# Attention on one Trainium2 core: places chosen per group, the causal mask on VectorE, x chunks loaded together

## The diff under test

It does four things. `attention_plan` takes its places from a table, `PLACES`, with a set for each phase and in it one for the first, second and last group and for each group number; its assumed costs are changed too (the row of maxima counts 4.5 us where it counted 2.6 us, a switch between kinds of product costs 0.1 us, a stream of wide products is favoured by a small amount). In the first attention phase (`own_mask`) the `tri` product is left out, and VectorE takes the maxima of diagonal tiles by one instruction that adds a mask tile and reduces. The four x chunks of the first batch are loaded into `attn`, free at that time, without waiting for one another, and the constants are loaded behind the third weight. The first projection waits for each part of its operands as it comes to need it, and the memset of the second `k_stack` comes behind the first splits of the weights.

```diff
-def attention_plan(rope, out_T):
+PLACES = {
+    False: {
+        "first": dict(chunks=(-1.734, 0.065, 2.025, -0.098), v=(-1.494, -1.328), st=(0.266, 2.446, 1.014, 1.265), s=(0.368, -1.135, -1.612, 0.279), vb=-2.416, w=2.568),
+        "second": dict(chunks=(1.841, 0.45, -0.142, 0.317), v=(0.849, 3.534), st=(0.92, 0.087, 1.344, 0.879), s=(0.597, 2.28, 0.303, -0.608), vb=2.482, w=7.426),
+        0: dict(chunks=(2.968, 2.735, -0.345, 2.127), v=(0.24, 2.109), st=(0.163, 0.417, 0.139, 1.151), s=(-0.301, -0.877, -0.175, 0.532), vb=-0.205, w=2.165),
...
+        "tile_0": 3.504, "tile_4": 4.051, "tile_step": 0.083, "pv": 0.064, "long": 0.239, "same": 0.038, "lo": -0.564, "x": 2.157},
+    True: {
...
+def attention_plan(rope, out_T, own_mask):
-    D, LINK, BACK = {}, 0.21, 0.12
+    LINK, BACK, ROW, SWITCH = 0.22, 0.22, 4.5, 0.1
+    WIDE = ("pv", "y", "vb", "xT", "rows")
+    meant = PLACES[rope]
+    def of(m, name):
+        return meant["first" if m == 0 else "second" if m == 1 else "last" if m == N - 1 else m % G][name]
...
-        for h, (first, last) in enumerate(((0.05, 0.42), (0.55, 0.98))):
+        for h in range(2):
+            first, last = of(n, "st")[2 * h], of(n, "st")[2 * h + 1]
...
-            return max(t, after(("nT", e[1], e[2])) + 2.6)
+            return ([(("exp",) + st_list[u - 2][1:], BACK)] if u >= 2 else []) + [(("nT", m, e[2]), ROW)]
...
-                at, place, name = min((c for c in can if c[0] <= soon), key=lambda c: c[1])
+                near = WIDE if engine == "PE" and was_wide else ()
+                name = min((c for c in can if c[0] <= soon), key=lambda c: c[1] - (meant["same"] if c[2] in near else 0.0))[2]
...
+        own_mask = bias is None
+        if own_mask:
+            mask, masked = sb("mask", [P, HS]), sb("masked", [P, 2, HS], BF16)
...
+        def x_tile(t):
+            return attn[:, t, :] if t < KT else x_raw[:, t % 2, :]
...
-                    if t >= 2:
+                    if t >= KT + 2:
                         sp.wait_ge(x_lo_done, t - 1)
-                    sp.dma_start(x_raw[:, t % 2, :], x_cols[e[1], e[2]]).then_inc(x_raw_in[t % 2], 16)
-                    if t == KT - 1:
-                        load_constants()
+                    sp.dma_start(x_tile(t), x_cols[e[1], e[2]]).then_inc(x_first_in[t] if t < KT else x_raw_in[t % 2], 16)
...
-            for s in KS:
-                pool.memset(s[96:97, :, :, :].bitcast(F32), 1.0).then_inc(const_done, 1)
-            pool.wait_ge(const_done, 2)
+            pool.memset(KS[0][96:97, :, :, :].bitcast(F32), 1.0).then_inc(const_done, 1)
+            pool.wait_ge(const_done, 1)
...
                     dve.wait_ge(s_psum, u + 1)
-                    dve.tensor_reduce(dst, s_bank[u % 2][:, 0:width], AX.X, ALU.max, negate=True).then_inc(max_done, 1)
+                    if own_mask and qt // 4 == ch:
+                        dve.tensor_tensor_reduce(masked[:, u % 2, 0:width], s_bank[u % 2][:, 0:width], mask[:, HS - width:HS], scale=-1.0, scalar=3e38,
+                                                 op0=ALU.add, op1=ALU.min, accum_out=dst).then_inc(max_done, 1)
+                    else:
+                        dve.tensor_reduce(dst, s_bank[u % 2][:, 0:width], AX.X, ALU.max, negate=True).then_inc(max_done, 1)
...
-            def project(out, i, h, part):
+            def project(out, i, h, part, first=False):
                 for q in (2 * part, 2 * part + 1):
                     (a, d), k = TERMS[q // KT], q % KT
+                    if first:
+                        if (a, d) == (0, 0):
+                            pe.wait_ge(x_hi_done, k + 1)
+                        elif d:
+                            pe.wait_ge(x_lo_done, k + 1)
+                        elif k == 0:
+                            pe.wait_ge(w_lo_done, 1)
...
-                    if qt // 4 == ch:
+                    if qt // 4 == ch and not own_mask:
                         last = pe.matmul(s_bank[u % 2][:, width - P:width], c.ident_b[:, :], c.tri[:, :], start=False, stop=True,
                                          skip_group_check=True)
```

More of the change, by code:

```diff
@@ L226, in s_tiles @@
         return [("s", m, j, qt, ch) for qt in range(4, TT) for j in range(HG) for ch in range(2)]
[L228 to L237, removed]
@@ L239, in tile_at @@
     def tile_at(t):
         b, tt = t // TT, t % TT
[L241 to L245, removed]
-        for h, (first, last) in enumerate(((0.05, 0.42), (0.55, 0.98))):
-            tiles = [(kt, j) for kt in range(4 * h + 4) for j in range(HG)]
-            placed = spaced([("st", n, h, kt, j) for kt, j in tiles], [width(h, kt) + 60 for kt, _ in tiles], n + first, n + last)
+        return 4 * b + (meant["tile_0"] + meant["tile_step"] * tt if tt < 4 else meant["tile_4"] + meant["tile_step"] * (tt - 4))
@@ L249, in attention_plan @@
+    st, pv, s, proj = [], [], [], []
+    for n in groups:
+        for h in range(2):
+            first, last = of(n, "st")[2 * h], of(n, "st")[2 * h + 1]
+            order = [(kt, j) for kt in range(4 * h + 4) for j in range(HG)]
+            placed = spaced([("st", n, h, kt, j) for kt, j in order], [width(h, kt) + 60 for kt, _ in order], n + first, n + last)
             st += placed
             begin = [placed[HG * kt][0] for kt in range(4 * h + 4)] + [n + last, n + last + 0.03]
-            pv += [(begin[kt + 1] + 0.02, ("pv", n, h, kt)) for kt in range(4 * h + 4)]
@@ L252, in attention_plan @@
[L252 to L299, removed]
+            pv += [(begin[kt + 1] + meant["pv"], ("pv", n, h, kt)) for kt in range(4 * h + 4)]
@@ new lines, in attention_plan @@
+            order = s_tiles(n, h)
+            first, last = of(n, "s")[2 * h], of(n, "s")[2 * h + 1]
+            s += spaced(order, [s_width(e[3], e[4]) + 150 for e in order], n + first, n + last)
+        for c, p in enumerate(of(n, "chunks")):
+            proj += spaced([("proj", n, c, k) for k in range(6)], [1] * 6, n - 1 + p, n - 1 + p + meant["long"])
+        for h, p in enumerate(of(n, "v")):
+            proj += spaced([("v", n, h, k) for k in range(6)], [1] * 6, n - 1 + p, n - 1 + p + meant["long"])
@@ new lines, in attention_plan @@
+    ends = [(p + meant["lo"], e[1], e[2]) for p, e in proj if e[0] == "proj" and e[3] == 5]
+    halves = [(m, h) for m in groups for h in range(2)]
+    chunks = [(b, k) for b in range(B) for k in range(KT)]
+    x_at = {b: 4 * b + meant["x"] if b else -2.0 for b in range(B)}
+    lines = {
+        "PE": {
+            "st": st, "pv": pv, "s": s, "proj": proj,
+            "vb": [(m + of(m, "vb"), ("vb", m, h)) for m, h in halves],
+            "rows": [(-9.0, ("rows", m, h)) for m, h in halves],
+            "y": [(tile_at(t) + 0.02 * k, ("y", t, k)) for t in tiles for k in range(KT)],
+            "xT": [(tile_at(t) + 0.1, ("xT", t)) for t in (tiles if out_T else ())]},
+        "ACT": {
+            "exp": [(p, ("exp",) + e[1:]) for p, e in st],
+            "hi": [(p, ("hi", m, c)) for p, m, c in ends],
+            "flat": [(p, ("flat", m, c)) for p, m, c in ends if rope],
+            "VT": [(p, ("VT", e[1], e[2])) for p, e in proj if e[0] == "v" and e[3] == 5],
+            "V": [(m + of(m, "vb"), ("V", m, h)) for m, h in halves],
+            "nT": [(-9.0, ("nT", m, h)) for m, h in halves],
+            "w_hi": [(m + of(m, "w") if m + i else -2.0, ("w_hi", m, i)) for m in groups for i in range(3)],
+            "x_hi": [(x_at[b], ("x_hi", b, k)) for b, k in chunks],
+            "xT_out": [(tile_at(t) + 0.12, ("xT_out", t)) for t in (tiles if out_T else ())]},
+        "DVE": {
+            "max": [(p, ("max",) + e[1:]) for p, e in s],
+            "rows_min": [(-9.0, ("rows_min", m)) for m in groups],
+            "swap": [(p, ("swap", m, c)) for p, m, c in ends if rope],
+            "turn": [(p, ("turn", m, c)) for p, m, c in ends if rope],
+            "lo": [(p, ("lo", m, c)) for p, m, c in ends],
+            "norm": [(-8.0, ("norm", n, h)) for n, h in halves],
+            "ys": [(tile_at(t) + 0.08, ("ys", t)) for t in tiles],
+            "yn": [(tile_at(t) + 0.1, ("yn", t)) for t in tiles],
+            "x_lo": [(x_at[b], ("x_lo", b, k)) for b, k in chunks]},
+        "POOL": {
+            "cut": [(p, ("cut",) + e[1:]) for p, e in st if e[3] >= 4 * e[2]],
+            "cos": [(p, ("cos", m, c)) for p, m, c in ends if rope],
+            "sin": [(p, ("sin", m, c)) for p, m, c in ends if rope],
+            "w_lo": [(m + of(m, "w") if m else -2.0, ("w_lo", m, i)) for m in groups for i in range(3)],
+            "pow": [(tile_at(t) + 0.09, ("pow", t)) for t in tiles]},
+        "SP": {
+            "w": [(m - 1.9 if m + i else -4.0, ("w", m, i)) for m in groups for i in range(3)],
+            "x": [(4 * b - 1.9 if b else -3.9 if k else -4.1, ("x", b, k)) for b, k in chunks],
+            "stack": [(p, ("stack", m, c, k)) for p, m, c in ends for k in range(2)],
+            "res": [(-1.0 if t < 2 else tile_at(t - 2) + 0.12, ("res", t)) for t in tiles],
```

(98 more changed lines are left out.)

123 lines of the change are left out of this document (66 added, 57 removed).

## What the kernel has to compute

```python
def _L0_attn_ref(hidden_states, w_qkv, w_o):          # w_qkv, w_o quantised and dequantised beforehand
    qkv = jnp.einsum('bsh,oh->bso', hidden_states, w_qkv)
    qkv = qkv.reshape(B, S, 3, num_heads, head_dim)
    ...
    scores = jnp.einsum('bhqd,bhkd->bhqk', q, k) * scale
    causal = jnp.tril(jnp.ones((S, S), dtype=bool))
    scores = jnp.where(causal, scores, jnp.finfo(scores.dtype).min)
    probs = jax.nn.softmax(scores, axis=-1)
    attn = jnp.einsum('bhqk,bhkd->bhqd', probs, v)
    ...
    return jnp.einsum('bsh,oh->bso', attn, w_o)

# the second attention: bias added to qkv, rotary applied to q and k, no output projection
x = _layernorm(x + _L0_attn_ref(x, L0_attn_w_qkv, L0_attn_w_o), axis=-1)
x = _layernorm(x + _L0_ffn_ref(x, L0_ffn_w_gate, L0_ffn_w_up, L0_ffn_w_down), axis=-1)
x = _layernorm(x + _L1_attn_ref(x, L1_attn_Wqkv_w, L1_attn_Wqkv_b), axis=-1)
x = _layernorm(x + _L1_ffn_ref(x, L1_ffn_router_w, L1_ffn_router_b, L1_ffn_expert_w, L1_ffn_expert_b), axis=-1)
```

## Where the time went without the edit

| | before |
|---|---|
| median of 3 runs | 3656.7 us (3656.65 to 3662.55) |
| the profiled execution's own time | 3658.19 us |
| span of its trace | 3656.5 us |
| TensorE (PE) busy | 3336.5 us, 91% |
| VectorE (DVE) busy | 2155.3 us, 59% |
| ScalarE (ACT) busy | 1425.5 us, 39% |
| GpSimd (POOL) busy | 1032.9 us, 28% |
| mean granted clock of TensorE | 0.955 |

### Its profile

How to read it: one execution, slowest core, us unless ns; L and a number is a source line. 1 busy time by engine, 2 the same in 40 slices (tenths; PEclk the granted TensorE clock), 3 DMA queues, 4 the chain that set the end, 5 groups by cost and what they waited for, 6 DMA issues and landing times. The chain is left out here.

```text
span 3656.5 us, 50183 instructions
## 1 busy us (share of the span) xinstructions
PE 3336.5 (91%) x18764; PEld 2220.5 (61%) x18764; DVE 2155.3 (59%) x4174; ACT 1425.5 (39%) x2617; POOL 1032.9 (28%) x1478
## 2 busy tenths in 40 slices
PE   6999999999998799999999998589898999998775
PEld 4555555555554588888888887455455555554354
DVE  3555555545554456866867766456566666565457
ACT  2453453453343333323332322245444544444325
POOL 2121121212211322222222220434333434331227
PEclk9999999999999899999999999799999999999887
DMA  8345444534521311311311310744355454452153
GB/s 153 61 78 106 79 78 90 94 61 96 87 36 61 130 48 66 118 58 61 124 47 61 125 46 23 158 64 85 76 102 84 82 97 81 73 101 39 49 181 127
DMA packets 180883, 309.39 MB, mean 85 GB/s; under 512 B 16160, under 2 KB 66592, under 8 KB 174496
## 3 DMA queue, kind: packets, MB, share of 16 engines
q1 hardware_dynamic: 178592, 305.63, 38.3%
q10 hardware_dynamic: 2048, 0.53, 0.1%
HBM read 146.19 MB, written 58.72 MB: 56 GB/s over the span
## 5 line engine op out<-in xcount | busy, mean ns | idle before, releaser
L762 DVE TENSOR_REDUCE a_nmax<-a_s 128x1 f32<-128x512 f32 (+3 forms) x1536 | 807.3, 553 | 772.6 <-PE a_s L862 393.4
L721 ACT ACTIVATE a_PT<-a_st 128x512 f32<-128x512 f32 (+3 forms) x1536 | 702.0, 489 | 777.2 <-PE a_st L883 753.2
L883 PE MATMUL a_st<-a_q_stack,a_k_stack 97*128 97x512 f32 (+3 forms) x1536 | 550.6, 402 | 75.1 <-DMA a_q_stack<-a_nmax_T 66.1
L642 POOL TENSOR_SCALAR_AFFINE_SELECT a_PT<-a_PT 128x128 f32<-128x128 f32 x1024 | 310.6, 310 | 1048.9 <-ACT a_PT L721 1038.0
L859 PE MATMUL a_s<-a_k_stack,a_q_stack 96*128 96x512 f32 (+3 forms) x1536 | 548.8, 396 | 30.8 <-DVE a_nmax L762 26.8
L883 PEld LDWEIGHTS a_st<-a_q_stack,a_k_stack 97*128 97x128 f32 x1536 | 276.4, 197 | 296.7 <-issue 134.5
L859 PEld LDWEIGHTS a_s<-a_k_stack,a_q_stack 96*128 96x128 f32 x1536 | 295.3, 197 | 160.4 <-DVE a_nmax L762 69.5
L899 PE MATMUL a_O<-a_PT,a_V 128*32 128x512 f32 (+3 forms) x3072 | 331.5, 504 | 5.4 <-POOL a_PT L642 4.6
L899 PE MATMUL a_SUM<-a_PT,ones 128*32 128x512 f32 (+3 forms) x3072 | 320.6, 489 | 0.0
L814 PE MATMUL a_p<-a_x_hi,a_w_hi 128*128 128x512 f32 x768 | 247.6, 423 | 64.5 <-DVE a_x_lo L736 55.7
L1142 ACT ACTIVATE f_silu_gate<-f_gate 128x512 f32<-128x512 f32 x128 | 76.5, 598 | 471.9 <-PE f_up L1300 471.9
(11 more groups left out here) (177 smaller groups left out, 5291.5 us busy)
## 6 DMA issues: line engine op xcount, KB each, us to landing
a_q_stack<-a_hi SPq DMA_DIRECT2D x128, 256.0 KB, 5.8
a_k_stack<-a_hi SPq DMA_DIRECT2D x128, 256.0 KB, 5.8
a_w_raw<-in_wqkv SPq DMA_DIRECT2D x96, 256.0 KB, 4.0
a_q_stack<-a_lo SPq DMA_DIRECT2D x64, 256.0 KB, 7.1
a_k_stack<-a_lo SPq DMA_DIRECT2D x64, 256.0 KB, 7.3
s_x<-a_xn SPq DMA_DIRECT2D x64, 256.0 KB, 3.2
f_part_raw<-in_wg SPq DMA_DIRECT2D x16, 1024.0 KB, 4.9
f_part_raw<-in_wu SPq DMA_DIRECT2D x16, 1024.0 KB, 4.9
```

Of the source, the lines that this page charges most:

```text
L642: pool.affine_select(out=diag, in_=diag, compare_op=ALU.is_ge, fill=0.0, base=0, pattern=[[1, P]], channel_multiplier=-1).then_inc(cut_don ...
L721: act.activation(PT[:, u % 8, 0:width], st_bank[u % 2][:, 0:width], ACT.Exp).then_inc(exp_done, 1)
L762: dve.tensor_reduce(dst, s_bank[u % 2][:, 0:width], AX.X, ALU.max, negate=True).then_inc(max_done, 1)
L883: pe.matmul(st_bank[u % 2][:, 0:(h + 1) * HS - q0], KS[n % 2][0:97, kt // 4, j, kt % 4 * P:(kt % 4 + 1) * P], QS[n % 2][0:97, h, j, q0 - h ...
```

## On the chip

Run time went down by 4.6%.

| | before | after |
|---|---|---|
| median | 3656.89 us (3656.65 to 3662.55, 4 runs) | 3490.41 us (3485.57 to 3491.36, 4 runs) |
| ratio | | 0.9536 (95% interval 0.9524 to 0.9548) |
| span of the trace | 3656.5 us | 3489.6 us |
| mean granted clock of TensorE | 0.955 | 0.963 |

The page after has this line for the engines' busy times, to be held against the earlier trace rows.

A forecast was written before the change was run, and what follows sets the result against it. TensorE, busy 91% of the span, was taken to bound both attention phases. The terms 25 + 10 + 30 = 65 us off 3656.7 us gave 3592 us, with a range of 3550 to 3635 us.

The forecast's parts named there:

- The mask product: First attention phase: 512 of 1024 tri products leave TensorE's stream, at 0.04 to 0.1 us each, about 25 us off.
- The start: Both attention phases: four x chunks loaded at once, converted by about 19 us; about 5 us each, 10 in all.
- The order: Both attention phases: the new plan takes back about 30 of 75 us TensorE waits for maxima, much in the second.
- The way to the other side: Attention: new places put projections or rows late, 32 group passes gain 3 to 4 us each, about 3730 us; slower 0.05.

## Looking back

### Why the prediction was wrong: right causes, each too small, and the order by a factor of four

**What was forecast.** 65 us faster: 25 us for 512 mask products that leave TensorE's stream, 10 us for the x chunks loaded together, 30 us for the new order. It came out 166.5 us faster (3656.89 to 3490.41 us, ratio 0.9536). Put back one at a time, the mask product, the old start and the old order cost 32.2, 19.5 and 119.6 us. The main cause is the order in which the attention plan puts the work of neighbouring groups: with the order of before alone put back, the kernel took 3610.05 us.

**The mask product: right, somewhat low.** The forecast priced a product not by its recorded 0.23 us but by how soon the next one starts, 0.04 to 0.1 us. For 512 products that is 20 to 51 us, and it took 25 us, near the low end, without a reason. With the product put back and every order held the kernel took 3522.61 us, 32.2 us more. In the trace 28.9 us of it lie in the first attention phase, the only one that was changed, which is 0.056 us each. That VectorE would not feel the mask was right: its add-and-reduce of 128x512 took 687 ns where the plain reduction took 688 ns, with 83 ns more to read the result.

**The start: right cause, half its size.** The forecast had the last chunk split by about 19 us and took 5 us a phase. Its conversion began at 12.86 us instead of 22.00 us, 9.1 us sooner. With the start put back the kernel took 3509.91 us, 19.5 us more for two phases. The step that failed was the guess of when the chunks land: loaded without waiting for one another they were all there before 13 us. The opposite mistake was near as well: TensorE's first product moved by 15.4 us (24.46 to 9.03 us), but the last chunk, without which the first projection cannot finish, moved by 9, and with the start put back the two phases were 9.0 and 8.3 us longer.

**The order: the step that failed.** The forecast took two waits from the list, 66 us for the row of maxima to land in `q_stack` and 8.8 us for maxima in the first phase, and reckoned with 30 us of these 75, so it took the sum of named waits for the most that an order can give. With the old order put back the cost was 119.6 us, four times the 30. Three things were missing.

First, the list of waits was not complete: in the second phase the score products waited another 18.0 us for maxima, which the forecast left out:

```profile
PE a_s L859 <- DVE a_nmax L762: 18.0, 29, 2.5
```

From the kernel with the old order to the changed one the waits at the first `st` of a half group fell from 66.7 to 42.2 us and those of score products for maxima from 29.7 to 3.4 us. (The 66.7 and 42.2 us hold one wait each, of 7.7 and 4.8 us, that the profile calls "issue" and that stands at the same place.) That is 51 us, of which the row, on which the forecast rested, is 24.5. The row itself did not become faster: the median of its 64 transfers went from 2.1 to 2.4 us (the last number of each line, before and after).

```profile
a_q_stack<-a_nmax_T ACTq DMA_DIRECT2D x64, 8.0 KB, 2.1
a_q_stack<-a_nmax_T ACTq DMA_DIRECT2D x64, 8.0 KB, 2.4
```

What changed is how much other work lies between the row and its reader: over the 64 rows, by the timelines, the first `st` starts 6.7 us after the row's issue in the median and 2.6 us at the least in the kernel before, as with the old order put back, and 10.3 us and 4.4 us in the changed one.

Second, a wait can cost more than its own length, since the granted clock falls during a long one and stays low behind it. This is what TensorE, in the kernel before, does at one such place. The row of maxima is sent by an 8 KB DMA from ScalarE while SyncE has just sent 256 KB copies into the stacks (start, time, instruction, idle before):

```profile
2445.32 1.20 SPq L598 DMA_DIRECT2D a_k_stack<-a_hi  x2
2446.56 0.61 SPq L598 DMA_DIRECT2D a_k_stack<-a_lo  x1
2447.27 1.21 SPq L598 DMA_DIRECT2D a_q_stack<-a_hi  x2
...
2448.05 0.51 ACTq L713 DMA_DIRECT2D a_q_stack<-a_nmax_T  x1
2448.52 0.60 SPq L598 DMA_DIRECT2D a_q_stack<-a_lo  x1
...
2448.96 1.08 PE L814 MATMUL a_p<-a_x_lo,a_w_hi 128*128 128x512 f32 x4
2449.88 0.62 PE L814 MATMUL a_p<-a_x_hi,a_w_lo 128*128 128x512 f32 x2
...
2459.62 1.22 PE L883 MATMUL a_st<-a_q_stack,a_k_stack 97*128 97x512 f32 x2 [7.64 <-DMA a_q_stack<-a_nmax_T]
...
2462.91 1.05 PE L814 MATMUL a_p<-a_x_lo,a_w_hi 128*128 128x512 f32 x2
2463.76 0.63 PE L883 MATMUL a_st<-a_q_stack,a_k_stack 97*128 97x512 f32 x1
```

and by stretches around it (length, then TensorE's busy time; the last three columns are granted clock, DMA share, GB/s):

```profile
2440.00:2450.00 10.00, 9.53 (x78) 5.57 (x78) 6.86 (x13) 3.76 (x11) 2.61 (x9) 1.00 0.37 55
2450.00:2456.00 6.00, 1.98 (x10) 1.15 (x8) 2.15 (x5) 0.69 (x1) 0.00 (x0) 0.96 1.07 125
2456.00:2466.00 10.00, 6.38 (x17) 4.53 (x18) 2.56 (x4) 2.80 (x5) 4.02 (x6) 0.51 0.56 77
2466.00:2476.00 10.00, 10.00 (x77) 5.83 (x79) 6.65 (x12) 5.36 (x14) 6.23 (x14) 1.00 0.28 32
```

The first `st` came 11.6 us after the row was issued, and TensorE stood for 7.64 us, from 2451.98 us on. From 2456 to 2466 us its granted clock was 0.51, the lower of its two levels, 1.2 GHz; the first 3.6 us of that were still the wait, and the other 6.4 us were work. Two 128x512 products of a projection took 0.85 us from their start to the next instruction there (from 2462.91 us on), where four had taken 0.92 us at the full clock before the wait (from 2448.96 us on): 0.43 against 0.23 us each. The Trainium skill, "DMA: Bandwidth & Descriptors", section "Issuing engines are not separate DMA queues", says that DMAs of different issuing engines run on the same 16 DMA engines and interleave. The DMA share of 1.07 in the stretch of the wait agrees: all 16 were taken up (packets are counted where they start, so a share can pass 1). That the copies held the row up was not tested by a run. The Trainium skill, "TensorE: Matmul & The Clock Gate", section "HAM oscillation — how this bites in real kernels", tells of the same pattern, a wait for a DMA between bursts of products after which the next burst starts at the lower clock; the 0.51 from 2456 to 2466 us agrees. Over the run, the time at the lower clock, twice the share not granted, was 2 x 0.049 x 3612.8 = 354 us with the old order and 2 x 0.037 x 3489.6 = 258 us with the new one, 96 us less. In a part of that time TensorE was idle anyway; the table below counts the busy part alone.

Third, the sum took no account of how closely products follow one another inside busy time. Records of products overlap, so a stall shorter than a record is not idle time. With the old order and the new one, over both attention phases (2360.2 and 2240.4 us, 120 us apart), the split is this. The first row is length less busy time in the stretches; the second is half of the busy time under the trace's clock records of the lower level, an estimate that takes a product to last twice as long there (the pair above, 0.43 against 0.23 us, is a little under that); the third is what is left. Both kernels run the same products in these phases (12996 and 12995 records).

| TensorE in the attention phases | old order | new order | difference |
|---|---|---|---|
| idle | 232.6 us | 177.8 us | -54.8 us |
| lost to the lower clock while busy | 89.1 us | 57.0 us | -32.1 us |
| the rest of the busy time | 2038.5 us | 2005.6 us | -32.9 us |

A forecast from waits alone sees the first row only. The third is a remainder: shorter stalls inside overlapping records would look so, but no run took apart what it is made of.

**What in the order did it.** Both parts of it, the planner's assumed costs and the table of places. Put back with the new places, the old costs took 44.6 us; with the old places, 44.8 us. The old places took 75 us with the new costs (3565.3 against 3490.41 us). These totals add up, but only by chance, as the traces show by phases (the end of the first phase, which starts with the launch, and the length of the second; in two executions of a phase that no edit touched, this length differed by 4.3 us):

| kernel | first phase | second phase |
|---|---|---|
| changed | 1126.9 us | 1122.5 us |
| old costs, new places | 1170.3 us | 1125.7 us |
| new costs, old places | 1147.9 us | 1177.7 us |
| old places, new costs but for the row of maxima (2.6 us) | 1181.2 us | 1181.1 us |
| old costs, old places | 1167.3 us | 1201.9 us |
| before | 1211.6 us | 1204.4 us |

With the new places the costs matter in the first phase (43.4 us) and hardly in the second (3.2 us). The table gives 21.0 us in the first phase and 55.2 us in the second with the new costs, but with the old ones nothing in the first (1170.3 against 1167.3 us) and 76.2 us in the second. So what either part is worth depends on the other. The one number for the landing of the row of maxima, 2.6 us instead of 4.5 us, took 41.9 us with the old places (3607.21 against 3565.3 us), 33.3 us of them in the first phase; with the new places it was not tried alone. The forecast named this number as a source of the gain, and that was right. Which entries of the table count was not tried. The gain is not one event: it comes in every batch of 8 half groups. Time per batch, read from the normalisations of `attn` in the timelines (the first of the second phase from the last FFN product):

| batch | before | mask and start only, old order | after |
|---|---|---|---|
| first phase, 1 | 333.9 us | 317.1 us | 316.9 us |
| 2 | 278.4 | 272.9 | 262.2 |
| 3 | 283.1 | 268.4 | 259.2 |
| 4 | 269.6 | 260.8 | 242.8 |
| second phase, 1 | 366.6 | 356.3 | 344.0 |
| 2 | 275.9 | 276.0 | 257.8 |
| 3 | 270.0 | 270.4 | 255.1 |
| 4 | 256.5 | 262.3 | 229.4 |

The middle column is the kernel with the old places and the old costs. The order gives nothing in the first batch and 9 to 18 us in each later one of the first phase, and 12 to 33 us in each of the second.

**The way to the other side.** The forecast's strongest risk, that the new places put some work late and add 3 to 4 us to each of 32 group passes, did not come: the longest wait for a row in the changed kernel is 4.8 us.

### What to carry to other kernels

On an engine that bounds the kernel at 91% busy, do not take the sum of its named waits as the most that a new order can give: here idle time fell by 55 us and the order gave 120 us, since about 32 us of lower clock and 33 us inside busy time came back as well. In a static plan, look at the spread of an assumed latency and not at its median alone: the row of maxima landed after 2.1 us in the median, but one of its transfers kept its reader waiting until 11.6 us after its issue, and a plan with 2.6 us was 42 us slower than one with 4.5 us, the old places in both. Judge such numbers together with the order that they make, phase by phase: the same set of costs was worth 3 us or 24 us in the second phase, depending on the table beside it, while the totals looked the same. Price an early start by when the last operand is ready rather than by when the first product runs: here the last chunk came 9 us sooner and 8 to 9 us a phase were kept, where the first product ran 15.4 us sooner.

### What the runs showed of the hardware that was not expected

An 8 KB DMA issued at 2448.05 us in the kernel before, behind 256 KB copies of another engine, released its reader only 11.6 us later; its median time from issue to landing over that kernel is 2.1 us. Around the end of a wait of 7.64 us the granted clock was 0.51 for 10 us, the first 3.6 us of them still in the wait. The VectorE instruction that adds a mask to scores in PSUM and reduces them takes the time of the plain reduction (687 and 688 ns for 128x512), followed by a second instruction of 83 ns to read the result.
